# Plain fp32 matmuls in place of three rounded ones for the output product of an attention block

### What is the reference?

```python
def _L0_xattn_ref(x, latents, mask, g1, b1, g2, b2, Wq, Wkv, Wout):
    xn = layer_norm(x, g1, b1)
    ln_lat = layer_norm(latents, g2, b2)
    q = ln_lat @ Wq
    kv = jnp.concatenate([xn, ln_lat], axis=1) @ Wkv
    k, v = jnp.split(kv, 2, axis=-1)
...
    weight = jnp.einsum('bhld,bhnd->bhln', q * scale, k * scale)
...
    weight = jax.nn.softmax(weight.astype(jnp.float32), axis=-1).astype(q.dtype)
    out = jnp.einsum('bhln,bhnd->bhld', weight, v)
    out = out.transpose(0, 2, 1, 3).reshape(b, l, heads * dim_head)
    return out @ Wout
...
x = x + jnp.tanh(g_xattn[0]) * _L0_xattn_ref(ctx_1024, _layernorm(x, axis=-1), ...)
x = x + jnp.tanh(g_ffn[0]) * _L0_ffn_ref(_layernorm(x, axis=-1), ...)
```

### Which lines change?

The output product of the attention multiplies px by Bw with one plain fp32 matmul for each head, on operands that aren't split. px and Bw are held once, in fp32, and not as a rounded part and a remainder. So VectorE no longer writes remainders of px (64 passes over 128x512) nor of Bw (four), and what waited for these waits for ScalarE's copy. The buffers of the experts' stage are laid out anew over the smaller px; all else is as before.

```diff
--- before.py
+++ after.py
@@ -93,7 +93,7 @@
         tanhs = sb("tanhs", [P, 2])
 
         A = sb("A", [P, 2, HEADS, D], F32R)
-        Bw = sb("Bw", [P, 2, HEADS, D], F32R)
+        Bw = sb("Bw", [P, HEADS, D])
 
         tok = sb("tok", [P, 2, GB, D])
         X = sb("X", [P, 2, 2, GB, D], F32R)
@@ -141,27 +141,27 @@
 
 
         with ExitStack() as first:
-            sb("px_of_parity_0", [P, 2, GB, HEADS, S], F32R, first)
+            sb("px_and_q", [P, 3, 2, GB, HEADS, S], F32, first)
             wq_sb = sb("wq_sb", [P, HEADS * DH], F32, first)
             wkv_sb = sb("wkv_sb", [P, 2 * HEADS * DH], F32, first)
             wout_sb = sb("wout_sb", [P, HEADS // 2, D], F32, first)
             gate_sb = sb("gate_sb", [E, D], F32, first)
             w_t = sb("w_t", [P, 3 * HEADS // 2, P], F32, first)
         with ExitStack() as second:
-            px = sb("px", [P, 2, 2, GB, HEADS, S], F32R, second)
+            px = sb("px", [P, 2, GB, HEADS, S], F32, second)
             q = sb("q", [P, 2, 2, GB, HEADS, S], F32R, second)
         with ExitStack() as third:
             hid = sb("hid", [P, TOP_K, 2, FC, CAP], F32R, third)
-            hid_full = sb("hid_full", [P, 4, CAP], F32, third)
             yet = sb("yet", [P, ROWS], F32, third)
             ye = sb("ye", [P, 2, SC, D], F32, third)
             silu = sb("silu", [P, 2, CAP], F32, third)
+
+            px_bytes = 2 * GB * HEADS * S * 4
+            used = (hid, yet, ye, silu)
+            sb("rest_of_px", [P, px_bytes - bytes_of(used)], U8, third)
+            hid_full = sb("hid_full", [P, 4, CAP], F32, third)
             xe_t = sb("xe_t", [P, 2, 2, SC * P], F32R, third)
             xe = sb("xe", [P, 2, SC, ROW], F32, third)
-
-            px_bytes = 2 * 2 * GB * HEADS * S * 4
-            used = (hid, hid_full, yet, ye, silu, xe_t, xe)
-            sb("rest_of_px", [P, px_bytes - bytes_of(used)], U8, third)
             ewt = sb("ewt", [P, 2, 3, 2, FC, P], F32R, third)
             ew = sb("ew", [P, 2, 3, FC, P], F32, third)
             x1_all = sb("x1_all", [P, NT, D], F32, third)
@@ -198,7 +198,7 @@
         s_done, max_done, exp_done = sem("s_done"), sem("max_done"), sem("exp_done")
         recip_done, norm_done = sem("recip_done"), sem("norm_done")
         tr_done, tr_hi, tr_lo = sem("tr_done"), sem("tr_hi"), sem("tr_lo")
-        px_done, px_hi, px_lo = sem("px_done"), sem("px_hi"), sem("px_lo")
+        px_done, px_copied = sem("px_done"), sem("px_copied")
         y_done, y_copied, yt_done = sem("y_done"), sem("y_copied"), sem("yt_done")
         x1_done, t_stats_step, t_rstd_step = sem("x1_done"), sem("t_stats_step"), sem("t_rstd_step")
         xn_done, xnt_done, xnt_copied = sem("xn_done"), sem("xnt_done"), sem("xnt_copied")
@@ -623,7 +623,7 @@
             def ab_round(k):
                 act.wait_ge(ab_done, k + 1)
                 h0 = 8 * (k % 4 // 2) + k % 2
-                dst = (A if k < 4 else Bw)[:, 0, h0:h0 + 7:2]
+                dst = A[:, 0, h0:h0 + 7:2] if k < 4 else Bw[:, h0:h0 + 7:2]
                 act.activation(dst, setup_bank(k)[:].rearrange("p (h d) -> p h d", h=4), ACT.Copy,
                                scale=SCALE if k < 4 else 1.0).then_inc(ab_hi, 1)
 
@@ -666,10 +666,10 @@
                     act.wait_ge(px_done, v - 1)
                 act.copy(probs_t[:, i % 2, 0], tr_bank[:]).then_inc(tr_hi, 1)
 
-            def px_round(v, p, i):
+            def copy_px(v, p, i):
                 b, hf = divmod(i, 2)
                 act.wait_ge(px_done, v + 1)
-                act.copy(flat(px[:, p, 0, b, 8 * hf:8 * hf + 8]), px_bank[:]).then_inc(px_hi, 1)
+                act.copy(flat(px[:, p, b, 8 * hf:8 * hf + 8]), px_bank[:]).then_inc(px_copied, 1)
 
             def copy_y(n):
                 act.wait_ge(y_done, n + 1)
@@ -691,7 +691,7 @@
                     if ln and i == 7:
                         xt_round(g + 2, p, r_bank)
                     if not (start and i < 2):
-                        px_round(u - 2, p if i >= 2 else 1 - p, (i - 2) % HALVES)
+                        copy_px(u - 2, p if i >= 2 else 1 - p, (i - 2) % HALVES)
                     if not (start and i < 1):
                         probs_round(u - 1, (i - 1) % 2, start and i < 3)
                     if more:
@@ -714,10 +714,10 @@
                 dst = turned_into(0, p, j)
                 act.copy(dst, turn_bank(e, j)[:, 0:dst.shape[1]]).then_inc(turned_hi, 1)
 
-            px_round(LAST - 2, 1, HALVES - 2)
+            copy_px(LAST - 2, 1, HALVES - 2)
             probs_round(LAST - 1, 1, False)
             copy_xnt(NG - 2)
-            px_round(LAST - 1, 1, HALVES - 1)
+            copy_px(LAST - 1, 1, HALVES - 1)
             gate_ratio(NG - 2)
             copy_y(NG - 1)
             turn_round(0, 0, 0)
@@ -869,21 +869,20 @@
                 if i == 0:
                     pe.wait_ge(X_lo, g + 1)
                 if not early:
-                    pe.wait_ge(px_lo, v)
+                    pe.wait_ge(px_copied, v)
                 product(px_bank[:], lambda a: X[:, p, a, i // 2], lambda b: probs_t[:, i % 2, b], 512
                         ).then_inc(px_done, 1)
 
             def out_heads(n, p, h0, h1):
 
                 if h0 == 0:
-                    pe.wait_ge(px_lo, n * HALVES + HALVES - 1)
+                    pe.wait_ge(px_copied, n * HALVES + HALVES - 1)
                 if h0 <= HEADS // 2 < h1:
-                    pe.wait_ge(px_lo, n * HALVES + HALVES)
+                    pe.wait_ge(px_copied, n * HALVES + HALVES)
                 if h0 == 0:
                     pe.wait_ge(y_copied, n + 1)
                 for h in range(h0, h1):
-                    mm = product(y_bank[:, 0:GT], lambda a: Bw[:, a, h], lambda b: px[:, p, b, :, h], GT,
-                                 start=h == 0, stop=h == HEADS - 1)
+                    mm = pe.matmul(y_bank[:, 0:GT], Bw[:, h], px[:, p, :, h], start=h == 0, stop=h == HEADS - 1)
                 if h1 == HEADS:
                     mm.then_inc(y_done, 1)
 
@@ -936,7 +935,7 @@
                     if start and i < 4:
 
                         if i >= 2:
-                            pe.wait_ge(ab_lo, 3 + i)
+                            pe.wait_ge(ab_hi, 3 + i)
                         combine_weights(4 + i)
                     if tail and i == 3:
                         route_logits(g - 2)
@@ -1105,10 +1104,9 @@
                 ins.then_inc(q_lo, 1)
 
             def ab_rest(k):
-                dst = A if k < 4 else Bw
                 h0 = 8 * (k % 4 // 2) + k % 2
-                rest(dst[:, 1, h0:h0 + 7:2], setup_bank(k)[:].rearrange("p (h d) -> p h d", h=4),
-                     dst[:, 0, h0:h0 + 7:2], ab_hi, k + 1, ab_lo, SCALE if k < 4 else None)
+                rest(A[:, 1, h0:h0 + 7:2], setup_bank(k)[:].rearrange("p (h d) -> p h d", h=4),
+                     A[:, 0, h0:h0 + 7:2], ab_hi, k + 1, ab_lo, SCALE)
 
             ln_stats(0, 0, 1)
             group_mask(0, 0)
@@ -1137,11 +1135,6 @@
                 dve.wait_ge(exp_done, (u + 1) * PAIRS)
                 dve.reciprocal(rsums[:, i % 2], sums[:, i % 2]).then_inc(recip_done, 1)
 
-            def px_rest(v, p, i):
-                b, hf = divmod(i, 2)
-                rest(flat(px[:, p, 1, b, 8 * hf:8 * hf + 8]), px_bank[:], flat(px[:, p, 0, b, 8 * hf:8 * hf + 8]),
-                     px_hi, v + 1, px_lo)
-
             def probs_rest(v, i):
                 rest(probs_t[:, i % 2, 1], tr_bank[:], probs_t[:, i % 2, 0], tr_hi, v + 1, tr_lo)
 
@@ -1230,8 +1223,6 @@
                     row_recip(u, i)
                     if ln and i == 7:
                         xt_rest(g + 2, p, r_bank)
-                    if not (start and i < 2):
-                        px_rest(u - 2, p if i >= 2 else 1 - p, (i - 2) % HALVES)
                     if not (start and i < 1):
                         probs_rest(u - 1, i - 1)
                     if not (not more and i == 7):
@@ -1240,8 +1231,6 @@
                         token_norm(g - 2, p)
                     if more:
                         q_rest(g + 1, 1 - p, i)
-                    if start and i < 4:
-                        ab_rest(4 + i)
                     if tail and i == 0:
                         residual(g - 2, p, h - 1)
                     if not more and i == 6:
@@ -1267,9 +1256,7 @@
                 dst, hi = turned_into(1, p, j), turned_into(0, p, j)
                 rest(dst, turn_bank(e, j)[:, 0:dst.shape[1]], hi, turned_hi, e * TURNS + j + 1, turned_lo)
 
-            px_rest(LAST - 2, 1, HALVES - 2)
             probs_rest(LAST - 1, 1)
-            px_rest(LAST - 1, 1, HALVES - 1)
             route(NG - 2)
             place(NG - 2, 0)
             residual(NG - 1, 1, NG // 2 - 1)
```

### What did one profiled run look like?

One profiled execution on the slowest core, in us unless ns is written; L12 is line 12 of the kernel. 1 busy time (PEld: TensorE's weight loads), 2 busy tenths in 40 slices (PEclk: granted clock), 3 DMA queues, 4 the chain that ended last, 5 costly groups with the idle time before them and its releaser, 6 DMA issues.

```text
span 483.1 us, 9689 instructions
## 1 busy us (share of the span) xinstructions
PE 420.1 (87%) x3025; PEld 380.3 (79%) x3025; DVE 324.7 (67%) x906; ACT 297.6 (62%) x961; POOL 226.2 (47%) x286
## 2 busy tenths in 40 slices
PE   4699999999999999999999999782399999999700
PEld 3698888988988988988888888571299999999600
DVE  2567867778888788788787675753066667666414
ACT  3378777677677677676676765520276667666413
POOL 4313524434654654653652442625126556556632
PEclk9999999999999999999999999885599999999955
DMA  6990000000100000000000010051613344310045
GB/s 188 220 254 6 22 1 2 23 12 12 30 29 13 28 27 20 18 27 11 11 24 12 13 33 1 16 154 37 184 37 111 104 115 117 112 50 22 23 119 160
DMA packets 44117, 28.96 MB, mean 60 GB/s; under 512 B 2957, under 2 KB 41115, under 8 KB 44080
## 3 DMA queue, kind: packets, MB, share of 16 engines
q1 hardware_dynamic: 41472, 24.30, 19.2%
q0 software_dynamic: 2304, 4.20, 2.7%
q10 hardware_dynamic: 304, 0.01, 0.0%
HBM read 17.46 MB, written 11.57 MB: 60 GB/s over the span
## 4 chain that ended last, share of the span: by engine, by line
PE 60%; issue 12%; POOL 8%; DVE 7%; DMA 7%; ACT 4%; SPq 1%; POOLq 0%; DVEq 0%
PE sc L774 18%; PE pxb L774 10%; PE q L774 10%; PE yb L774 9%; PE tr L863 5%; POOL y_tokens L569 4%; DMA y_tokens<-ye,row_i 3%; PE sc L850 2%; ACT probs L659 2%; POOL hid L564 2%; DVE neg_max L1133 1%; DMA y_pick<-y_tokens 1%; DVE px L1084 1%; DMA wkv_sb<-in_L_xattn_Wkv_dram 1%; DVE probs_t L1084 1%
## 5 line engine op out<-in xcount | busy, mean ns | idle before, releaser
L659 ACT ACTIVATE probs<-sc,neg_max 128x128 f32<-128x128 f32 x256 | 90.7, 367 | 72.4 <-DVE neg_max L1133 72.4
L487 POOL TENSOR_TENSOR probs<-probs,rsums 128x512 f32<-128x512 f32 x64 | 66.5, 1039 | 76.0 <-DVE rsums L1138 75.9
L774 PE MATMUL sc<-XT,q 128*128 128x128 f32 x768 | 99.6, 280 | 0.0
L774 PEld LDWEIGHTS sc<-XT,q 128*128 128x128 f32 x768 | 90.6, 191 | 7.7
L774 PE MATMUL pxb<-probs_t,X 128*128 128x512 f32 x192 | 56.9, 405 | 3.5 <-DVE probs_t L1084 3.4
L1084 DVE TENSOR_TENSOR px<-pxb,px 128x512 fp32r<-128x512 f32 x64 | 43.9, 685 | 22.6 <-ACT px L672 22.5
L774 PE MATMUL q<-XT,A 128*128 128x256 f32 x360 | 56.5, 295 | 0.2 <-DVE XT L1084 0.2
L774 PE MATMUL yb<-px,Bw 128*128 128x256 f32 x384 | 55.7, 287 | 0.4 <-DVE px L1084 0.3
L659 ACT ACTIVATION_READ_ACCUMULATOR probs<-sc,neg_max 128x1 f32 x256 | 52.0, 203 | 0.0
L1133 DVE TENSOR_REDUCE neg_max<-sc 128x4 f32<-128x512 f32 x64 | 44.1, 689 | 10.3 <-PE sc L774 9.0
L774 PEld LDWEIGHTS yb<-px,Bw 128*128 128x128 f32 x384 | 49.8, 193 | 1.1 <-DVE px L1084 1.0
(11 more groups left out here) (183 smaller groups left out, 768.4 us busy)
## 6 DMA issues: line engine op xcount, KB each, us to landing
x_slots<-empty SPq DMA_DIRECT2D x1, 2580.0 KB, 20.8
xe<-x_slots SPq DMA_DIRECT2D x8, 322.5 KB, 3.1
y_tokens<-empty SPq DMA_DIRECT2D x1, 2048.0 KB, 26.0
ew<-in_L_ffn_wi_gate_dram SPq DMA_DIRECT2D x8, 256.0 KB, 3.6
ew<-in_L_ffn_wi_up_dram SPq DMA_DIRECT2D x8, 256.0 KB, 4.0
ew<-in_L_ffn_wo_dram SPq DMA_DIRECT2D x8, 256.0 KB, 4.4
y_pick<-y_tokens SPq DMA_DIRECT2D x8, 256.0 KB, 5.0
tok<-in_ctx_dram SPq DMA_DIRECT2D x8, 128.0 KB
```

Source lines behind the costliest of these rows:

```text
L487: pool.tensor_tensor(probs[:, i % 2], probs[:, i % 2], rsums[:, i % 2].unsqueeze(2).broadcast_to((P, PAIRS, P)), ALU.mult).then_inc(norm_d ...
L659: act.activation(probs[:, r, j], sc_bank[r][:, j * P:(j + 1) * P], ACT.Exp, bias=neg_max[:, r, j:j + 1], accum_out=sums[:, r, j:j + 1]).th ...
L774: mm = pe.matmul(o, w(a), v(b), start=start and t == 0, stop=stop and t == 2, **kw)
```

### What were the times without the change?

| | |
|---|---|
| time, median of 3 runs | 484.88 us (483.61 to 485.66) |
| span of the profiled execution | 483.1 us, 9689 instructions |
| TensorE matmul busy | 420.1 us (87%), 3025 records |
| TensorE weight load busy | 380.3 us (79%) |
| VectorE busy | 324.7 us (67%) |
| ScalarE busy | 297.6 us (62%) |
| GpSimd busy | 226.2 us (47%) |
| TensorE's share of the chain that ended last | 60% |

### Faster or slower?

Change in run time: +1.6%.

The changed kernel takes 492.75 us (median of 4 runs, 491.07 to 494.23), the kernel before 485.09 us beside it (483.61 to 485.66): 1.0163 times as long, 95% interval 1.0129 to 1.0197. That is 7.7 us more by the medians. The profiled execution has a span of 492.4 us, 9.3 us more than that of before; it is one of the two longer ones of the changed kernel's four runs (two near 491 us, two near 494), so its stages add up to somewhat more than the medians do.

What follows compares the result with a forecast made beforehand. The prediction took TensorE to set the pace in the attention stage, so added TensorE time is paid in full. Its terms: 484.9 + 11.2 + 2.5 - 3 = 495.5 us, range 487 to 502.

Steps and rivals of the forecast that it cites:

- Two cycles a column: Output product in the attention stage: each plain fp32 record streams two cycles per column, 0.225 us at 256 columns.
- strongest rival: Output product: 135 ns is the weight-load floor, two heads take 0.47 us, kernel ends near 468 us; one chance in six.
- +11.2 us in the first seven groups: Attention stage, output product: each of 56 pairs of heads costs 0.20 us more, +11.2 us.
- +2.5 us for the last 16 heads: Output product of the last 16 heads, run partly at the lower clock: +2.5 us.
- the cold row: Profile row for the last 16 heads, partly at the lower clock: twelve records in 2.93 us.
- -3 us for VectorE's relief: Slots without output product, dropped Bw remainders and a little at the attention stage's end: 3 us given back.
- the slots without an output product: Four or five slots around 49 to 66 us: the 0.53 us px pass goes, each falls from 3.9 to 3.5 us.

### Why was the prediction right?

The forecast was 495.5 us, in a range of 487 to 502, slower with 0.79. The measured 492.75 us, 1.0163 times the time before, lies inside. The direction and the main mechanism were right: a plain fp32 record takes two cycles a column, TensorE sets the pace, and VectorE's relief is small. The sum was 2.75 us too high. Of its terms, the price of the first seven groups was a fifth too large, the price of the last 16 heads did not show, and the relief came in other places than forecast. (The terms as written add up to 495.6, not 495.5.)

**Main cause.** The kernel became slower because TensorE sets the pace of the attention stage (busy for 40 of 40 us from 180 to 220 us, before and after), and the two records of a plain fp32 product of 256 columns take 2 x 217 = 433 ns where the three rounded ones took 3 x 117 = 350 ns. With the plain matmuls put alone into the kernel before, all else kept, the time was 494.92 us against 485.25 us. With everything of the change but the plain matmuls, it was 482.37 us. So the form of the matmul costs 9.7 to 10.4 us, and what the change saves on VectorE gives 2.2 to 2.9 us of it back.

**Two cycles a column: right.** The forecast read the plain records of the weight setup (128 columns, eight records in 1.08 us, 135 ns each) as two cycles a column and expected 225 ns at 256 columns. 217 ns were measured, which at 2.4 GHz are 521 cycles for 256 columns. Its strongest rival, that 135 ns was the floor of loading weights and plain records of 256 columns would take 117 ns, is out. With 128 columns for each plain matmul the record took 112 ns; from 128 to 256 columns it grows by 105 ns, 0.82 ns a column, close to the 0.83 ns of two cycles. The 135 ns of the setup were not a clean price, as the same 128 columns take 112 ns in the stage; the reading of them as two cycles held by some luck. The Trainium skill (Perfetto Trace Analysis, Engine Utilization) puts the output rate of the array for FP32_LOW_HIGH at half the usual; if the two records of a plain fp32 matmul are of that kind, which the profile does not name, one of 256 columns takes as long as 512 columns at full rate. The trace agrees with that, with 217 ns against 230 ns for a rounded record of 512 columns.

**+11.2 us in the first seven groups: right in kind, a fifth too large.** The forecast put 0.225 us on each plain record, which made a pair of heads 0.20 us dearer. The measured four records of a pair take 0.87 us, 0.167 us more than the six rounded ones, and 56 pairs make 9.3 us. That stretch of the stage grew by 9.3 us with the plain matmuls alone, and by 8.8 us in the changed kernel (238.96 to 247.72).

**+2.5 us for the last 16 heads: wrong.** On balance nothing was paid there: from the last slot to the first expert weights it is 17.5 us with the plain matmuls alone, and 17.5 us before. In the kernel before, the first twelve of the 48 rounded records ran nearly all at the lower clock. The windows of before (the third last column is the granted clock, as a share of 2.4 GHz):

```profile
310.50:311.70 1.20, 0.03 (x1) 0.03 (x1) 1.20 (x3) 0.28 (x1) 1.20 (x3) 0.59 0.00 0
311.70:313.10 1.40, 1.40 (x3) 1.02 (x4) 0.62 (x2) 0.00 (x0) 1.22 (x2) 0.50 0.00 0
313.10:314.70 1.60, 1.50 (x7) 1.08 (x5) 0.69 (x1) 1.08 (x3) 1.16 (x2) 0.50 0.16 46
314.70:316.00 1.30, 1.28 (x6) 1.28 (x7) 0.69 (x1) 0.37 (x2) 0.00 (x0) 0.50 0.16 51
316.00:317.40 1.40, 1.40 (x8) 1.40 (x8) 0.00 (x0) 0.00 (x0) 0.00 (x0) 0.50 0.11 31
317.40:318.20 0.80, 0.80 (x6) 0.67 (x5) 0.00 (x0) 0.00 (x0) 0.00 (x0) 0.91 0.79 236
```

and after:

```profile
318.00:320.70 2.70, 0.00 (x0) 0.00 (x0) 1.51 (x7) 1.99 (x8) 2.32 (x5) 0.93 0.15 49
320.70:322.20 1.50, 1.43 (x3) 1.05 (x4) 0.83 (x3) 0.00 (x0) 1.32 (x2) 0.50 0.00 0
322.20:323.40 1.20, 1.20 (x7) 1.18 (x6) 0.00 (x0) 0.68 (x2) 0.90 (x2) 0.50 0.16 55
323.40:324.30 0.90, 0.90 (x6) 0.82 (x5) 0.38 (x1) 0.77 (x2) 0.39 (x1) 0.82 0.04 9
324.30:325.10 0.80, 0.80 (x5) 0.72 (x4) 0.32 (x1) 0.00 (x0) 0.00 (x0) 1.00 0.25 83
```

TensorE had waited 2.8 us for VectorE just ahead, in both kernels, and the clock fell towards the end of that wait. In before it stayed at 1.2 GHz until about 317.5 us, through nearly all of the first twelve output records (2.93 us in the chain of waits for the first four heads). In after it was back at 2.4 GHz at about 323.7 us, as the first eight plain records began (1.80 us in the chain, 225 ns each). The heads behind those did cost more: the next four took 1.38 us before and 1.73 us after, both at 2.4 GHz. By 0.083 us a head at that clock, 16 heads would cost 1.3 us (an estimate from the rows); the shorter stretch at the low clock, about 3.4 us where before has 6.8, gave that back.

The forecast took the cold row for a property of the place, and priced the plain records on top of it. By the mean clocks of such windows, the low clock lasted about 3.4 us there in three of the five traces and 6.8 us in two: 6.8 us in before (rounded matmuls) and in the kernel with 128 columns for each plain matmul, 3.4 us in the other three, of which one has rounded matmuls. So it follows neither the form of the matmul nor the remainders, with one trace of each kernel. That the term came out at nothing is then partly luck of the traces, and what fixes the length was not tested.

**-3 us for VectorE's relief: near in size, wrong in place.** Without the remainders but with rounded matmuls the kernel is 2.9 us faster than before; with the plain matmuls, dropping the remainders gives 2.2 us. But the forecast laid most of it on the slots without an output product, at 3.9 us each falling to 3.5, since the chain of waits ran over VectorE's px passes, 3.94 us apart. The starts of TensorE's mask matmuls, one for each slot, say otherwise. Two of them before:

```profile
50.80 0.28 PE L850 MATMUL sc<-mask_g,ones 1*128 1x256 bf16 x1
54.42 0.28 PE L850 MATMUL sc<-mask_g,ones 1*128 1x256 bf16 x1
```

and after:

```profile
51.81 0.28 PE L850 MATMUL sc<-mask_g,ones 1*128 1x256 bf16 x1
55.41 0.28 PE L850 MATMUL sc<-mask_g,ones 1*128 1x256 bf16 x1
```

That slot is 3.62 us before and 3.60 after, and TensorE is busy for all 3.62 us of it before: it had no idle time to give back. The chain over ScalarE and VectorE had the longer period there, 3.94 us, but TensorE still had work ready, and its own slots, 3.6 us and not the 3.5 of the forecast, are the length that counts. Only two slots of the nine gained clearly, 3.95 to 3.80 and 4.45 to 4.06 us, where TensorE no longer had enough work ready (it was busy for 3.86 of the 3.95 us and 4.07 of the 4.45 us). All nine gave 0.6 us, and the seven groups behind them 0.4 to 0.5, in a slot where TensorE had waited 0.3 us for a px pass.

At the end of the stage 0.6 to 0.9 us came back, more than the little that the forecast allowed. Shorter waits account for about 0.2 us of it: 0.1 us from the last slot to the last px product (5.88 to 5.77 us), and 0.1 us from there to the output product (1.39 and 1.38 us with the px pass on the chain, 1.28 without). The rest goes with where the stretch at the lower clock fell, and is not shown to be the relief's. The traces place 1.7 to 1.8 us of the 2.2 to 2.9 in these stretches; the rest lies in stages that differ as much from one trace to the next, and stays open.

**The terms together.** +9.3, 0 and -2.2 to -2.9 us make 6.4 to 7.1, against 7.7 us measured, within what the runs of a kernel differ (491.07 to 494.23 us). The forecast had +11.2, +2.5 and -3; the first two were too high by 1.9 and 2.5 us, the third gave back up to 0.8 us too much, and the range was wide enough to hold that.

### What carries over to other kernels?

Whether one plain fp32 matmul beats three rounded ones depends on the columns, not on the count of three against one. At 256 columns it is 433 ns against 350, and the plain form loses on an engine that sets the pace. At 128 columns two plain records took 2 x 112 = 224 ns, while rounded records of 128 columns (the scores, twelve in 1.49 us) take 124 ns, 372 for three; there the plain form should be the cheaper one, by these rows (the scores were not tried). Before a piece of another engine in a chain of waits is credited as a saving, measure the period of the pacing engine in that stretch. Where it had no idle time here, in the slot of 3.62 us, taking 0.5 us of VectorE's work off the chain gave 0.02 us.

### What was not expected of the hardware?

Rounded records cost no less at 128 columns (124 ns) than at 256 (117 ns), while plain ones halve, from 217 to 112 ns. The same wait of 2.8 us on TensorE went with 3.4 us at 1.2 GHz in three traces and with 6.8 us in two, in kernels that differ little up to that point; a row read in such a stretch of one execution is not a price for the next.
